# A gated cross-attention block with FP4 feed-forward: the first weight-quantising passes reordered, a constant filled by GpSimd and copied by DMA

## What was changed

Three things change. VectorE's fill of the rows of ones goes away; GpSimd fills them in the first buffer of `ks`, between its two fills of `va`, and two DMAs on SyncE's queue, issued behind the weight loads, copy them to the other two buffers. TensorE waits for those copies, before the bias product, where it waited for VectorE's fill. And in VectorE's loop `quantise_weights(0)` (iteration 2) and `(1)` (iteration 3) move from behind `low_part(xnT, ...)` to behind `row_max(g, 2)`; of the steps that they pass, iterations 2 and 3 have only `aggregate` (groups 1 and 2).

```diff
 @block.sync
             sp.dma_start(down_in.rearrange("p (t f) -> p t f", t=KD), w_down.rearrange("(t p) f -> p t f", p=P)).then_inc(c_loaded, 16)
+            sp.wait_ge(setup_fill, 2)
+            ones = slice(SCORE_ROWS, SCORE_ROWS + MAX_ROWS)
+            for e in range(1, OPS_BUFS):
+                sp.dma_start(ks[ones, e], ks[ones, 0]).then_inc(ones_copied, 16)
 ...
 @block.gpsimd
             nc.gpsimd.memset(va[:], 0.0).then_inc(setup_fill, 1)
             pool.wait_ge(setup_fill, 1)
+            nc.gpsimd.memset(ks[SCORE_ROWS:SCORE_ROWS + MAX_ROWS, 0], 1.0).then_inc(setup_fill, 1)
+            pool.wait_ge(setup_fill, 2)
             nc.gpsimd.memset(va[:, :, :, :, 16:17], 1.0).then_inc(setup_fill, 1)
 ...
 @block.vector
-            nc.vector.memset(ks[SCORE_ROWS:SCORE_ROWS + MAX_ROWS], 1.0).then_inc(ones_ready, 1)
             weights_low(0, ATTENTION_TILES)
 ...
                 if (g := group(it, 2)) is not None:
                     low_part(xnT, XNT, xnT_hi, xnT_lo, g)
-                if it == 2:
-                    quantise_weights(0)
-                if it == 3:
-                    quantise_weights(1)
                 if (g := group(it, 8)) is not None:
                     quantise_h(g, 8)
                 if (g := group(it, 8)) is not None:
                     quantise_h(g, 9)
                 if (g := group(it, 6)) is not None:
                     quantise_x(g, 0)
                 if (g := group(it, 1)) is not None:
                     aggregate(stats, mv, ln1, ln1_scale, g)
                 if (g := group(it, 4)) is not None:
                     row_max(g, 2)
+                if it == 2:
+                    quantise_weights(0)
+                if it == 3:
+                    quantise_weights(1)
 ...
 @block.tensor
             weights_T(0, ATTENTION_TILES)
-            pe.wait_ge(setup_fill, 2)
-            pe.wait_ge(ones_ready, 1)
+            pe.wait_ge(setup_fill, 3)
+            pe.wait_ge(ones_copied, 16 * (OPS_BUFS - 1))
             pe.wait_ge(bias_v, 2)
             product(ring[:, 0, 0:D], ...)
```

More of the change, by code:

```diff
@@ L144, in flamingo_block @@
         setup_fill = sem("setup_fill")
-        ones_ready = sem("ones_ready")
+        ones_copied = sem("ones_copied")
         setup_act = sem("setup_act")
```

## The program it belongs to

```python
def _L0_xattn_ref(query, key, value, W_q, b_q, W_k, b_k, W_v, b_v, W_o, b_o):
    Q, K, V = query @ W_q.T + b_q, key @ W_k.T + b_k, value @ W_v.T + b_v   # then split into heads
    ...
    scores = jnp.einsum('bhqd,bhkd->bhqk', Q, K) / jnp.sqrt(jnp.float32(D_K))
    weights = jax.nn.softmax(scores, axis=-1)
    attn = jnp.einsum('bhqk,bhkd->bhqd', weights, V)
    ...
    return attn @ W_o.T + b_o

def fp4_quant_dequant(x):
    xb = x.reshape(shape[:-1] + (shape[-1] // BLOCK, BLOCK))
    scale = jnp.maximum(jnp.max(jnp.abs(xb), axis=-1, keepdims=True) / 6.0, jnp.float32(1e-12))
    idx = jnp.searchsorted(_MID, jnp.abs(xb / scale))
    return (_GRID[idx] * jnp.sign(xb / scale) * scale).reshape(shape)

def fp4_linear(x, w):
    return jnp.einsum('bsk,nk->bsn', fp4_quant_dequant(x), fp4_quant_dequant(w))
...
x = x + jnp.tanh(g_xattn[0]) * _L0_xattn_ref(_layernorm(x, axis=-1), ctx_1024, ctx_1024, ...)
n = _layernorm(x, axis=-1)
h = jax.nn.silu(fp4_linear(n, w_gate)) * fp4_linear(n, w_up)
return x + jnp.tanh(g_ffn[0]) * fp4_linear(h, w_down)
```

## Baseline

| | |
|---|---|
| median of 3 runs | 1901.46 us (1899.79 to 1905.72) |
| time of the profiled execution | 1899.06 us |
| its span | 1897.2 us |
| TensorE matmul (PE) busy | 1812.6 us, 96% |
| VectorE (DVE) busy | 1750.0 us, 92% |
| ScalarE (ACT) busy | 1370.1 us, 72% |
| GpSimd (POOL) busy | 1289.7 us, 68% |
| chain that ended last, by engine | PE 91%, DVE 5%, ACT 2%, issue 1%, POOL 1% |

### Profiler output for the unedited kernel

How to read it: one execution, slowest core, us unless ns; L and a number is a source line. 1 busy time by engine, 2 the same in 40 slices (tenths; PEclk the granted TensorE clock), 3 DMA queues, 4 the chain that set the end, 5 groups by cost and what they waited for, 6 DMA issues and landing times.

```text
span 1897.2 us, 50313 instructions
## 1 busy us (share of the span) xinstructions
PE 1812.6 (96%) x18232; PEld 1636.2 (86%) x18232; DVE 1750.0 (92%) x2863; ACT 1370.1 (72%) x3349; POOL 1289.7 (68%) x1740
## 2 busy tenths in 40 slices
PE   4589999999999999999999999999999999999986
PEld 3478998999999899999999999989999998999875
DVE  6659999999999999999999999999999999999996
ACT  3378778777777877777787777778777777877652
POOL 2347777777777777777777777777777777776641
PEclk8799999999999999999999999999999999999998
DMA  4755665565566556556655665665565566555300
GB/s 131 146 117 119 131 132 124 120 135 124 115 132 134 122 120 136 125 114 131 132 124 119 131 129 114 132 134 122 120 135 124 115 131 132 124 119 119 65 25 17
DMA packets 206470, 226.32 MB, mean 119 GB/s; under 512 B 27280, under 2 KB 193680, under 8 KB 193936
## 3 DMA queue, kind: packets, MB, share of 16 engines
q1 hardware_dynamic: 199696, 221.53, 55.1%
q10 hardware_dynamic: 6528, 1.57, 0.4%
HBM read 154.34 MB, written 67.11 MB: 117 GB/s over the span
## 4 chain that ended last, share of the span: by engine, by line
PE 91%; DVE 5%; ACT 2%; issue 1%; POOL 1%; ACTq 0%; POOLq 0%; DVEq 0%
PE ring L953 56%; PE pv_bank L1045 7%; PE s_bank L1057 6%; PE st_bank L1029 6%; PE ring L984 6%; PE ring L1077 5%; PE ring L1012 3%; PE ring L1002 2%; DVE ks L775 1%; DVE mneg L826 0%; PE pv_bank L1019 0%; DVE h L745 0%; DVE qh_v L748 0%; DVE qh_amax L739 0%; ACT pr L643 0%
## 5 line engine op out<-in xcount | busy, mean ns | idle before, releaser
L953 PE MATMUL ring<-wguT,xqT 128*128 128x512 f32 (+1 forms) x2304 | 582.4, 388 | 1.9 <-DVE uy L810 1.8
L643 ACT ACTIVATE pr<-st_bank 128x512 f32<-128x512 f32 x512 | 310.7, 607 | 219.7 <-PE st_bank L1029 211.2
L953 PEld LDWEIGHTS ring<-wguT,xqT 128*128 128x128 f32 x2304 | 399.6, 189 | 50.7 <-DVE uy L810 2.7
L826 DVE TENSOR_REDUCE mneg<-s_bank 128x8 f32<-128x1024 f32 x256 | 309.6, 1209 | 60.4 <-PE s_bank L1057 60.4
L493 POOL TENSOR_TENSOR h<-uy 128x512 f32<-128x512 f32 x128 | 247.7, 1935 | 43.6 <-DVE uy L805 37.2
L953 PE MATMUL ring<-wdT,hqT 128*128 128x256 f32 x1920 | 253.5, 284 | 0.0
L953 PEld LDWEIGHTS ring<-wdT,hqT 128*128 128x128 f32 x1920 | 241.6, 191 | 0.0
L497 POOL TENSOR_TENSOR h<-uy 128x192 f32<-128x192 f32 x128 | 114.1, 891 | 164.3 <-DVE uy L810 164.3
L1029 PE MATMUL st_bank<-qs,ks 99*128 99x128 bf16 x2048 | 201.4, 220 | 7.4 <-ACT pr L643 6.6
L1057 PE MATMUL s_bank<-ks,qs 96*128 96x128 bf16 x2048 | 159.6, 221 | 12.8 <-DVE mneg L826 11.5
L1057 PEld LDWEIGHTS s_bank<-ks,qs 96*128 96x128 bf16 x2048 | 124.4, 98 | 36.9 <-issue 22.1
(11 more groups left out here) (148 smaller groups left out, 4589.4 us busy)
## 6 DMA issues: line engine op xcount, KB each, us to landing
ks<-k_scr SPq DMA_DIRECT2D x384, 128.0 KB, 7.4
q_scr<-qparts SPq DMA_DIRECT2D x384, 64.0 KB
k_scr<-kparts SPq DMA_DIRECT2D x384, 64.0 KB
qs<-q_scr SPq DMA_DIRECT2D x64, 384.0 KB, 5.2
x_in<-in_x_dram SPq DMA_DIRECT2D x64, 256.0 KB, 8.7
c_in<-in_ctx_dram SPq DMA_DIRECT2D x64, 256.0 KB, 3.3
qs<-q_scr SPq DMA_DIRECT2D x64, 256.0 KB, 5.8
x<-in_x_dram SPq DMA_DIRECT2D x64, 256.0 KB, 2.7
```

Source lines behind the costliest of these rows:

```text
L643: nc.scalar.activation(pr[:, n % PR_BUFS], st_bank[:].rearrange("p (h t) -> p h t", h=4), ACT.Exp).then_inc(p_ready, 1)
L826: dve.tensor_reduce(mneg[:, b, 8 * (i % 2):8 * (i % 2) + 8], s_bank[:].rearrange("p j (h t) -> p (j h) t", t=SEQ), AX.X, ALU.max, negate=T ...
L953: ins = pe.matmul(dst, lhs[a][k], rhs[b][k], start=(first and k == 0 and i == 0), stop=(k == n - 1 and i == 2))
```

## A guess before measuring

The prediction took the steady part, TensorE 96% busy, as unchanged, so only the first 60 us could move. Late copies +0.3 us and earlier eviction -3.5 us gave -3.2 us: 1898.3 us, range 1893.5 to 1903.0.

## Measured

New time over old: 1.0021, so close to no change.

| | before | after |
|---|---|---|
| median of 20 runs each | 1899.81 us (1898.93 to 1905.72) | 1904.51 us (1902.85 to 1910.28) |
| ratio to before | | 1.0021, 95% interval 1.0015 to 1.0028 |
| profiled execution | 1899.06 us | 1909.03 us |
| its span | 1897.2 us | 1907.2 us |

The kernel became 0.21% slower by the ratio of the runs, 4.0 us (2.8 to 5.3); the two medians lie 4.7 us apart.

A forecast was written before the change was run, and what follows sets the result against it.

The forecast's parts named there:

- the time would stay within 0.3%: Whole kernel: time within 0.3% of before, chance 0.82; faster by more 0.13, slower by more 0.05.
- Only the start can move, and moves all behind it: First 60 us: only the pipeline's start can move, shifting everything behind it equally; the steady part keeps its instruction order.
- The copies come late, at 22.4 us, and the product 5.8 us late: Setup: copies behind the weight loads land at 22.4 us; the bias product waits, making the first groups' chain 5.8 us late.
- The strongest way to a slower kernel: Setup: copies land near 28 us, the 5.8 us grow to 12, chain ends 3 us later, 1904.5 us; no separate chance.
- The new order takes up the late product: Second group: aggregation at about 30.5 us instead of 34.61, next step near 41 against 39.8; +0.3 us in the sum.
- The eviction no longer waits for the splits, 3.5 us: ScalarE's eviction of gate and up transposes: splits long done, start at about 54.2 us instead of 57.70, 3.5 us earlier.
- the scores would gain the same: Scores after the eviction: gain the same 3.5 us, if their operands have landed.
- the durations on TensorE stay as they were: Steady part, TensorE 96% busy: instruction order kept, only the start moves; no term for changed durations.

## Afterwards

### Why the prediction was wrong

The main cause: with the change TensorE's product of the V bias with the output weights (the bias product), ahead of the loop, waits for two small copies that stand behind 2 MB of weight loads in SyncE's queue. It starts at 23.85 us instead of 16.64, and VectorE, ScalarE and GpSimd wait on it in turn. With that wait alone moved behind the product, and the copies as late as ever, the kernel took 0.9966 of its time before (6.5 us faster) instead of 1.0021 (4.0 us slower). The order of the passes is a gain of its own: alone it gave a ratio of 0.998 (3.8 us faster), while the copies with their wait alone gave 1.0056 (10.6 us slower).

Forecast were 3.2 us less, 1898.3 us with a range up to 1903.0; measured were 4.0 us more, 1904.51 us. That the time would stay within 0.3% held (0.21%). Step by step:

- **Only the start can move, and moves all behind it: right in the main.** Between the results of the first and the 61st group, 1646 us apart, the lag went from 7.54 to 7.58 us. Behind the 61st another 2.4 us were lost in the profiled execution, at a lower clock.
- **The copies come late, at 22.4 us, and the product 5.8 us late: right mechanism, 1.4 us short.** The last weight load was issued at 16.61 us (15.51 before), and the copies landed at 23.57. The strongest way to a slower kernel, copies near 28 us and 1904.5 us, was therefore not what happened; that the measured median is 1904.51 us is luck.
- **The new order takes up the late product, so that the second group's next step comes within half a microsecond of today, and the second passes (`quantise_weights(1)`) end about where they did: wrong, and this is the step that failed.** The passes ended at 59.78 us instead of 53.06, and the transposes behind them started 6.7 us late where 0.3 had been put. Four things make up the 6.4 us between. The sum itself slipped: it had the second group's normalisation at 41 us against 39.8, which is 1.2 us late and not 0.3. The product was 1.4 us later than forecast, and the normalisation ran at 42.37 us against 39.73. Then VectorE was still in the first passes, which took 12.3 us instead of 9.8, until 44.56 us, so that the second began at 46.49 against 43.25, 3.2 us late instead of 2.6. And the second took 13.3 us where 9.8 had been taken for granted, 3.5 us more. The length of a pass had been carried over from stretches in which GpSimd idled beside it. Once the aggregation ran first, GpSimd's splits of queries and keys fell into the passes, and a pass of 0.89 us became 1.74. With the splits kept out until the passes were through, all passes took 9.8 us again, and each split 1.15 us.
- **The eviction no longer waits for the splits, 3.5 us: right.** It started 1.15 us after the transposes instead of 4.6 us. So 6.7 us less 3.4 are the 3.3 us by which it was late. That the scores would gain the same was wrong by 1.0 us: ScalarE now follows right behind the transposes and waits for them, and eight of them took 1.97 us instead of 1.09 at a lower clock. That makes 4.3 us late at the first scores, where the forecast had 3.2 us of gain.
- **That the durations on TensorE stay as they were** was assumed throughout, and is not so in every execution: the 1144 matmuls between the first scores and the first result took 112.6 to 117.5 us in the traces of the eight kernels.

The trace of the kernel before had the stretched passes in it, where the down weights are quantised beside the third group's splits (timeline of all engines, 75 to 87 us). The `tensor_reduce` and the split beside it leave each other alone; the next pass over the tile, with two inputs, takes 2.19 us and not the 1.62 of the first passes, and the 16-bit pass behind it 1.73 and not 0.89:

```profile
76.14 1.61 DVE L739 TENSOR_REDUCE qh_amax<-uy 128x88 f32<-128x1408 f32 x1
76.19 1.17 POOL L466 TENSOR_TENSOR kf<-kf,kparts 128x512 f32<-128x512 f32 x1 [0.67 <-ACT kf L572]
...
78.32 1.16 POOL L470 TENSOR_TENSOR qparts<-qf,qparts 128x512 bf16<-128x512 f32 x1
...
78.77 2.19 DVE L745 SCALAR_TENSOR_TENSOR uy<-uy,qh_r 128x1408 f32<-128x1408 f32 x1
79.43 2.54 POOL L470 TENSOR_TENSOR kparts<-kf,kparts 128x512 bf16<-128x512 f32 x1
80.99 1.73 DVE L748 TENSOR_SCALAR qh_v<-uy 128x1408 uint16<-128x1408 uint16 x1
```

The stretched passes are not a loss that could simply be taken off: with the splits held back the kernel took 1.0023 of before, the same as with the change. The term that could be taken off is the wait.

The Trainium skill, "SBUF — State Buffer", section "SBUF: two separate sides", says that VectorE and GpSimd share one port pair as an exclusive lock. Whichever comes first holds it for a whole instruction, where VectorE's operation is in a two-port mode, or has two SBUF inputs while GpSimd's reads SBUF. The traces agree: a pass with two inputs, or in 16 bits, that starts during a split ends about one undisturbed pass length after it (0.75 us for a pass of 0.89), and the next split waits for that pass in turn, while `tensor_reduce` over a tile of the same shape, with one input, takes 1.58 to 1.62 us in every kernel, beside a split too.

How much of the clock's loss belongs to the change can be read from the single executions, for each of which the mean granted clock is known. At 0.983 or more ten executions of the kernel before took 1898.87 to 1899.83 us, and at 0.984 or more five of the kernel with the change 1902.85 to 1904.13: about 4 us apart, as the lag of 4.3 us at the first scores has it. At 0.973, the clock of the profiled execution of after (1909.03 us), the kernel before took 1905.7 to 1905.8. So much of what that trace shows behind the first scores is a lower clock that the kernel before has at times too. Nor does it go with the late product: with the new order alone, the product at 16.64 us, the same 1144 matmuls took 116.2 us, as with the change; with the splits held back, the product at 24.34 us, 113.5.

What stays open is what decides the clock of an execution, and why moving the wait was worth 10.5 us by the ratios and only 7.05 us at the first scores (65.96 against 58.91). By the executions at 0.984 or more alone it was worth about 8 us (four of 1892.58 to 1896.09 us).

### What to carry to other kernels

A wait for a constant belongs ahead of the first instruction that reads it, not at the end of the setup: here a small copy landed only 0.3 us after the last load ahead of it in its queue (23.57 against 16.61 + 6.7 us), and one early wait passed that on to every engine. When an order is changed so that two engines work at the same time, durations from the old trace hold only for what ran beside them there: look at what will now run beside them, VectorE's 16-bit and two-input passes and GpSimd's element-wise work above all, and look in the old trace for a place where they already meet. Two changes made in one step should be timed apart; here one gained 3.8 us and the other lost 10.6. The two together lost 4.0; with intervals of about 2 us on each, that is not told apart from their sum.

### What the runs showed of the hardware

- A 24 KB copy within SBUF, issued from 17.98 us on behind weight loads, took 5.6 us to land; of two such copies issued from 8.34 us with little in flight, the second had landed at most 4.9 us after its issue began at 9.2.
- VectorE's passes and GpSimd's element-wise splits stretch each other, VectorE's to as much as 2.6 times their length: 16-bit passes from 0.53 to 1.36 us and from 0.89 to 1.89, a float32 pass with two inputs from 1.62 to 2.36 (with the wait moved) and 2.19 (before). A split goes from 1.15 to as much as 2.54 us. A `tensor_reduce` of 1.61 us beside a split of 1.17 (before, 76.14 us) shows no stretch on either side.
- In the profiled execution of after TensorE sat idle for 13.5 us before the late product, and the granted clock from 20 to 40 us was 0.55, near the lower of its two levels, against 0.81 before. The idle time alone doesn't give this: with the copies and the old order it was 13.9 us, and the clock from 20 to 40 us 0.97.
- A VectorE fill of 3 partitions x 12288 bf16 took 10.30 us, a GpSimd fill of 3 x 4096 took 3.51 us.
